# One elementwise product of the first attention layer, on GpSimd in place of VectorE

**Profiler page.** The page is one execution under the profiler, slowest core; times in us unless marked ns, Lnnn a source line. Parts: engine busy times, 40 slices in busy tenths (PEclk is TensorE's granted clock), DMA queues, the critical chain, the costliest instruction groups (busy, mean ns, idle before and its releaser), DMA issues. The chain is left out here.

```text
span 6532.6 us, 64959 instructions
## 1 busy us (share of the span) xinstructions
PE 4369.1 (67%) x15481; PEld 2568.7 (39%) x15481; DVE 5100.4 (78%) x12778; ACT 2668.5 (41%) x5657; POOL 3531.1 (54%) x3057
## 2 busy tenths in 40 slices
PE   0123320333323444499999998999999996988886
PEld 0023310332322222255555554555555553544443
DVE  5768884999958999477777775899999994777775
ACT  2337751555535666222222222233333333444443
POOL 0007776777717665344444440666666644777776
PEclk9567765556565666699999999999999998999998
DMA  4227764767736776244444442444444434666663
GB/s 85 75 56 192 194 173 113 212 213 215 215 107 205 243 244 227 99 140 137 137 138 138 138 138 102 129 138 138 138 138 138 138 117 147 192 186 182 185 184 108
DMA packets 784850, 1011.16 MB, mean 155 GB/s; under 512 B 110593, under 2 KB 621252, under 8 KB 783130
## 3 DMA queue, kind: packets, MB, share of 16 engines
q1 hardware_dynamic: 552242, 567.62, 29.4%
q0 software_dynamic: 96208, 213.87, 11.5%
q10 hardware_dynamic: 136080, 226.42, 10.2%
HBM read 652.65 MB, written 354.98 MB: 154 GB/s over the span
## 5 line engine op out<-in xcount | busy, mean ns | idle before, releaser
L2469 PE MATMUL r_pm<-r_hm,r_w 128*128 128x448 f32 x3584 | 1369.1, 540 | 1.8 <-DVE r_at L2665 1.8
L2424 POOL DMA_INDIRECT r_r<-hr,r_idx x784 | 1017.4, 1298 | 305.1 <-issue 214.0
L2619 DVE SCALAR_TENSOR_TENSOR r_hm<-r_types,r_ht 128x896 f32<-128x896 f32 x896 | 1039.1, 1195 | 141.2 <-PE r_pm L2469 102.0
L2469 PEld LDWEIGHTS r_pm<-r_hm,r_w 128*128 128x128 f32 x3584 | 674.0, 191 | 629.2 <-issue 615.2
L1620 PE MATMUL y_pt<-ident,y_xn 128*128 128x128 f32 x784 | 181.7, 424 | 794.1 <-ACT y_xn L1657 794.1
L1154 POOL DMA_INDIRECT own0s<-q_r,place_i x392 | 393.9, 1005 | 550.7 <-DVEq L1380 439.6
L1566 POOL DMA_INDIRECT y_r<-own,y_idx x392 | 522.9, 1334 | 119.5 <-issue 119.5
L2820 POOL DMA_INDIRECT out<-f_xn,f_odx x392 | 411.8, 1050 | 127.5 <-issue 119.1
L1566 POOL DMA_INDIRECT y_r<-t,y_idx x392 | 412.8, 1053 | 119.4 <-issue 118.5
L1620 PEld LDWEIGHTS y_pt<-ident,y_xn 128*128 128x128 f32 x784 | 159.6, 226 | 807.6 <-ACT y_xn L1657 807.6
L2812 POOL DMA_INDIRECT f_r<-x,f_idx x392 | 391.3, 998 | 143.2 <-issue 118.2
(11 more groups left out here) (539 smaller groups left out, 10589.0 us busy)
## 6 DMA issues: line engine op xcount, KB each, us to landing
r_lines<-lin SPq DMA_DIRECT2D x112, 896.0 KB, 6.4
f_lines<-lin SPq DMA_DIRECT2D x56, 1344.0 KB
states<-y_r SPq DMA_DIRECT2D x56, 952.0 KB, 9.1
x<-y_xn ACTq DMA_DIRECT2D x56, 896.0 KB, 5.6
r_types<-lin SPq DMA_DIRECT2D x112, 448.0 KB, 4.0
y_se<-own0s SPq DMA_DIRECT2D x28, 959.0 KB, 7.4
own<-q_r SPq DMA_DIRECT2D x98, 266.0 KB, 5.2
t<-y_tr ACTq DMA_DIRECT2D x28, 924.0 KB, 4.0
```

The source lines that it names most:

```text
L2424: pool.indirect_dma_start(out=r[u % 4][:, q, :], out_offset=None, in_=g.hr[n], in_offset=bass.IndirectOffsetOnAxis(ap=idx[u % 4][:, q:q + ...
L2469: last = mm(pm[:, a, 0:HALF], w[:, k, :], hm[:, k, a * HALF:(a + 1) * HALF], start=(k == 0), stop=(k == TYPES - 1))
L2619: nc.vector.scalar_tensor_tensor(hm[:, k, :], types[u % 2][:, 0, :], float(k), ht[u % 2][:, :], ALU.is_equal, ALU.mult).then_inc(masked, 1)
```

**Timings so far.**

| | before |
|---|---|
| time, median of 3 | 6543.43 us |
| the profiled execution's own time | 6534.31 us |
| its span | 6532.6 us |
| TensorE / VectorE / ScalarE / GpSimd busy | 4369.1 / 5100.4 / 2668.5 / 3531.1 us |
| mean granted TensorE clock | 0.84 |
| own rows' products (L1930), 28 of them, first and last start | 1087.2 and 1831.6 us |

**Computes.**

```python
log_x = logmap0(h, C).reshape(N, H, D)
x_i = log_x[dst]
x_j = log_x[src]
alpha = jnp.einsum('ehd,hd->eh', x_i, att_i) + jnp.einsum('ehd,hd->eh', x_j, att_j)
alpha = jax.nn.leaky_relu(alpha, NEG_SLOPE)
alpha = segment_softmax(alpha, dst, N)
msg = x_j * alpha[:, :, None]
out = jax.ops.segment_sum(msg, dst, num_segments=N)
out = out.reshape(N, H * D) + conv_bias
out = jax.nn.relu(out)
return proj(expmap0(out, C), C)
```

**Modification.** The product of the own rows leaves VectorE. VectorE signals `weighed` once the weights are scaled, GpSimd waits for it after it has issued the gathers of the following unit, makes the product in place and signals `owned_by`, and VectorE waits for that ahead of the final sum. GpSimd's loop gets one step more at its end for this.

```diff
+        weighed = g.sem(pre + "weighed")
+        owned_by = g.sem(pre + "owned_by")
...
-                    for t in lsteps(part, 0):
+                    for t in lsteps(part, 1):
                         for u in step(part, t, 0):
...
                             gathers(u, range(0, K))
+                        if first:
+                            for u in step(part, t, 1):
+                                own_rows = se[u % NS][:, :, 0:D].rearrange("p k (h d) -> p k h d", h=heads)
+                                by = e2[u % 2][:, 1, :, :].unsqueeze(3).to_broadcast([P, K, heads, dh])
+                                pool.wait_ge(weighed, lth(i, u))
+                                pool.tensor_tensor(own_rows, own_rows, by, ALU.mult).then_inc(owned_by, 1)
...
                             own.link(tt(w[:, :, :, :], w[:, :, :, :],
                                         den[:, :, :].unsqueeze(1).to_broadcast([P, 2, K, heads]), ALU.mult))
                             if first:
-                                ss = se[u % NS]
-                                own.mark(tt(hv(ss[:, :, 0:D]), hv(ss[:, :, 0:D]), wide(w[:, 1, :, :]), ALU.mult))
+                                v.sem_inc(weighed, 1)
...
                                 own.link(tt(hv(o[:, :, :]), hv(r[u % 4][:, 1:K1, 0:D]), wide(w[:, 0, :, :]), ALU.mult))
+                                v.wait_ge(owned_by, lth(i, u))
                                 own.link(tt(o[:, :, :], o[:, :, :], se[u % NS][:, :, 0:D], ALU.add))
                                 v.sem_inc(mixed, 1)
```

**Forecast.** VectorE's chain was taken to bound the layer; with the products excluding each other, a step's end grows from 6.45 to 8.6 us, 2.1 us over 28 steps: 59 us, 6602 us. Predicted 6598 us, range 6544 to 6615.

**Effect.** Run time stayed within half a per cent, up by 0.5%.

| | before | after |
|---|---|---|
| time, median of 5 runs | 6543.43 us (6539.02 to 6543.6) | 6574.35 us (6572.34 to 6577.57) |
| ratio to before, 95% interval | | 1.005 (1.0035 to 1.0065) |
| the profiled execution's own time | 6534.31 us | 6574.35 us |
| its span | 6532.6 us | 6572.6 us |

A forecast was written before the change was run, and what follows sets the result against it.

The forecast's parts named there:

- That VectorE sets the pace of the layer: In this layer VectorE is busy 724 of 781 us, GpSimd 545, so VectorE's chain at the step's end matters.
- That the two engines exclude each other: At the step's end GpSimd's product and VectorE's y_ob product run in turn, 8.6 us in place of 6.45.
- The mis-sized term: GpSimd's product over 1,792 elements at the step's end, put at about 4.15 us from an 896-element row of 2.09 us.
- the prediction's 59 us: Slowdown over the layer's 28 steps if the two products exclude each other, 2.1 us a step, giving 6602 us.
- That GpSimd's own loop is not the limit: GpSimd's loop in this layer would take 26 to 28 us a step, below the 29.7 us of VectorE.
- The way to the other side: Step's end: GpSimd's product takes 3.4 us, nothing excluded; VectorE wins 0.7 us a step, 6523 us; chance of faster 0.07.
- the two free-running cases: Step's end, engines side by side: GpSimd's product at 3.4 us gives 6523 us, at 4.15 us about 6545 us.

**Why the prediction was right, and which term was off.**

The prediction was 6598 us, slower by about 55 us, with a range from 6544 to 6615 us; the time was 6574.35 us.

**The main cause.** The kernel became 30.9 us slower (6543.43 to 6574.35 us) because GpSimd's product shuts out VectorE's next operation while it runs, when that operation has all its operands in SBUF, the memory where the kernel's other tiles lie. A minimum over 14 elements that takes 0.17 us before the change takes 3.22 us after it, as it begins 0.01 us behind GpSimd's product and ends with it. So a product of 2.03 us on VectorE was replaced by a stop of 3.20 us of VectorE, 1.24 us more at the end of each steady step. Shown twice: with VectorE not waiting for the result at all, the product going to a tile that nobody reads, the kernel still took 28.5 us more than before; and with one operand of VectorE's next product (that of the edges' rows, `y_ob`) moved to PSUM, the memory of TensorE's results, and the two tiny operations of the norm moved behind the last sum, the two products ran side by side and the kernel took 14.8 us less than before, while the same order with all operands in SBUF took 31.2 us more.

**That VectorE sets the pace of the layer** was right. With the product made by nobody the kernel took 47.6 us less, 1.7 us for each of the 28 steps out of a product's 2.03; the median step fell by 1.95, and 3.2 us were lost in a wait of VectorE for a gather at the start of the layer, 7.56 us in place of 4.32.

**That the two engines exclude each other** was the prediction's main step, taken from a gather that was held until 0.8 us after the end of a VectorE operation, and it was right: both wide products and the last sum stand in a row. It holds in either order, as the prediction said. In one step of the run in which nobody waits for GpSimd's result, VectorE's product had begun first, and GpSimd's took 4.39 us in place of 3.21. Which operation is held was told wrongly: it was not the y_ob product but the minimum over 14 elements ahead of it. The sum is the same in either order, and with the two tiny operations moved behind the sum the y_ob product was held in their place, 5.08 us for its 2.02.

The Trainium skill, "SBUF — State Buffer", section "SBUF: two separate sides", says that VectorE and GpSimd share a pair of ports under an exclusive lock, taken by VectorE's two-port modes or, against a GpSimd operation that reads SBUF, by an operation with two SBUF inputs, and that the loser blocks fully. The traces agree: the y_ob product with two SBUF inputs took 5.08 us beside GpSimd's, and with one of them in PSUM 2.02 us. The minimum, with one input, was held too; no run shows whether it ran in a two-port mode.

**The mis-sized term** was GpSimd's product, "about 4.15 us": it took 3.20, and VectorE's own record of the held operation, 3.22 us, bears that out. The 4.15 was twice a GpSimd sum over 896 elements with other operands, 2.09 us. With the product cut in two, 896 elements took 1.69 us, so the size scales as the prediction took it, but the row was no fit for this operation; with a sum in its place it took 3.20 us again, so it is not the kind of arithmetic. The error is 0.95 us x 28 = 27 us, and the prediction's 59 us less 27 are 32, against 30.9 measured. The prediction's point of 6598 us was 24 us too high for this. That 32 and 30.9 lie so close is partly luck: in the traces the 26 steady steps together grew by 28.9 us only, and 5.8 us came at the start of the layer, from something that the prediction did not have. Of these 34.7 us the timed medians show 30.9; why they show less stays open.

By the Trainium skill, "GPSIMD Engine Reference", section "Elementwise — side-by-side cycle accounting", a two-input operation costs about 2.6 cycles an element at 1.2 GHz, an estimate of 3.9 us for 1,792 elements. The trace does not agree for these operands: 3.20 us, and the measurement decides.

**That GpSimd's own loop is not the limit** was right. The prediction put GpSimd's own work at 26 to 28 us a step (its terms, taken at their ends, give 25.6 to 28.7). After the change GpSimd waits 2.64 us for VectorE's signal in a steady step of 28.74 us, which leaves 26.1 us of its own.

**What the prediction left out** are the two first steps, in which GpSimd comes to its product only after the gathers of the next unit. VectorE's sum waited 6.65 us in each of them and their ends grew by 4.8 us each, 9.6 us, of which 4.0 came back from an idle time of VectorE ahead of the second unit. Another part was returned in the steady state: the median step grew by 1.09 us, where its end grew by 1.24; why the rest of the step became shorter was not tried.

**The way to the other side**, a cheaper product and no exclusion, was half real: the product was cheaper than thought, 3.20 us, but the exclusion held. It opened only when an operand was moved to PSUM: then the time ended 14.8 us below before. (The prices of the two free-running cases were a little off by the prediction's own terms: 3.4 us and two signals of 0.1 leave a gain of 0.8 us a step and not 0.7, and no change would be 6543 and not 6545 us.)

**What to carry to other kernels.**

Before work goes from VectorE to GpSimd, look in the trace at whether an operation of one is stretched while the other runs; if so, expect that the moved work is not hidden but stands in VectorE's chain at GpSimd's speed, even where nobody waits for its result. A busy time that rises after work has left an engine (here by 23 us) is the sign, and the row to look for is a tiny operation with a long duration. Where an operand of VectorE's next operation can live in PSUM, try that: here the two then ran side by side, and only the real wait for the result was left, 1.29 us a step.

**What the runs showed of the hardware that was not expected.**

A minimum over 14 elements is held as fully as a product over 1,792: 3.22 us for 0.17. In the 26 steady steps of the change GpSimd's product began 0.01 to 0.02 us ahead of VectorE's operation and always went first. Where VectorE's product had begun 0.69 us earlier, in one step of the run without the wait, GpSimd's was the one held, 4.39 us for 3.21. ScalarE's 14 operations beside the products kept their 5.48 us. VectorE's held time is counted as busy: over the layer VectorE is busy 744.98 us after the change and 668.28 us with the weights in PSUM, though the latter has more instructions (2,751 and 2,725). GpSimd's elementwise price hangs on the operands: 1.69 us for 896 elements here, 2.09 in another phase of the same kernel.
